# Reordered stores and sums of x, and the second pass's beta sums on VectorE, in a factorization-machine layer

**Profile.** The page is one execution under the profiler, slowest core; times in us unless marked ns, Lnnn a source line. Parts: engine busy times, 40 slices in busy tenths (PEclk is TensorE's granted clock), DMA queues, the critical chain, the costliest instruction groups (busy, mean ns, idle before and its releaser), DMA issues. The chain is left out here.

```text
span 800.5 us, 9817 instructions
## 1 busy us (share of the span) xinstructions
PE 776.9 (97%) x3382; PEld 635.8 (79%) x3382; DVE 557.1 (70%) x642; ACT 410.4 (51%) x564; POOL 374.2 (47%) x332
## 2 busy tenths in 40 slices
PE   8998999899999999999999999999999999997998
PEld 5876878678888888888888888888888888876886
DVE  6699457985766566666666765766577656688784
ACT  5464445465555555555546555655555544562330
POOL 0153256435553555465446545654555365523333
PEclk9999999999999999999999999999999999998999
DMA  8596764156633463456146614651663256449633
GB/s 337 190 404 252 270 202 160 36 203 243 211 119 109 165 219 112 141 186 229 37 145 211 211 33 156 233 183 30 226 218 119 59 209 216 162 176 347 221 138 143
DMA packets 66738, 145.35 MB, mean 182 GB/s; under 512 B 4864, under 2 KB 41728, under 8 KB 64384
## 3 DMA queue, kind: packets, MB, share of 16 engines
q1 hardware_dynamic: 66688, 144.72, 51.1%
HBM read 102.76 MB, written 41.94 MB: 181 GB/s over the span
## 5 line engine op out<-in xcount | busy, mean ns | idle before, releaser
L432 PE MATMUL bank<-t_hi,s_hi 128*128 128x512 f32 x1116 | 437.9, 392 | 18.3 <-DVE s_lo L736 6.6
L436 PE MATMUL bank<-t_lo,s_hi 128*128 128x512 f32 x1124 | 438.9, 390 | 0.2 <-DVE t_lo L675 0.2
L438 PE MATMUL bank<-t_hi,s_lo 128*128 128x512 f32 x1116 | 435.4, 390 | 0.0
L432 PEld LDWEIGHTS bank<-t_hi,s_hi 128*128 128x128 f32 x1116 | 210.5, 189 | 68.2 <-DVE s_lo L736 8.6
L436 PEld LDWEIGHTS bank<-t_lo,s_hi 128*128 128x128 f32 x1124 | 211.9, 189 | 44.1 <-DVE t_lo L675 0.7
L438 PEld LDWEIGHTS bank<-t_hi,s_lo 128*128 128x128 f32 x1116 | 210.4, 189 | 44.0
L910 POOL TENSOR_TENSOR r<-r 128x512 f32<-128x512 f32 x70 | 107.7, 1538 | 226.3 <-ACT r L591 226.3
L779 DVE TENSOR_REDUCE sums<-cs 128x128 f32<-128x1024 f32 x128 | 155.5, 1215 | 76.6 <-ACT cs L610 71.8
L763 DVE TENSOR_TENSOR cs<-bank,r 128x512 f32<-128x512 f32 x70 | 48.3, 691 | 90.7 <-PE bank L438 87.9
L914 POOL TENSOR_TENSOR cs<-r 128x512 f32<-128x512 f32 x70 | 91.1, 1301 | 27.4 <-issue 18.3
L873 POOL TENSOR_TENSOR t_lo_in<-t_lo_in 128x1024 f32<-128x1024 f32 x36 | 87.1, 2421 | 30.0 <-PE bank L438 29.7
(11 more groups left out here) (52 smaller groups left out, 352.4 us busy)
## 6 DMA issues: line engine op xcount, KB each, us to landing
s_hi<-s_hi_kept SPq DMA_DIRECT2D x30, 896.0 KB, 5.2
s_lo<-s_lo_kept SPq DMA_DIRECT2D x30, 896.0 KB, 6.9
t_lo_in<-beta_p SPq DMA_DIRECT2D x16, 1024.0 KB, 7.2
s_lo_in<-x_p SPq DMA_DIRECT2D x16, 512.0 KB, 4.5
acc_kept<-cs SPq DMA_DIRECT2D x16, 512.0 KB, 7.7
acc<-acc_kept SPq DMA_DIRECT2D x64, 128.0 KB, 5.4
acc_kept<-acc SPq DMA_DIRECT2D x64, 128.0 KB, 1.8
s_hi_kept<-s_hi SPq DMA_DIRECT2D x8, 896.0 KB, 3.7
```

Source lines behind the costliest of these rows:

```text
L432: nc.tensor.matmul(to, s_hi[:, slot, s_op, cols], hi[:, k, :], start=start, stop=False, skip_group_check=True)
L436: nc.tensor.matmul(to, s_hi[:, slot, s_op, cols], lo[:, k, :], start=False, stop=False, skip_group_check=True)
L438: return nc.tensor.matmul(to, s_lo[:, slot, s_op, cols], hi[:, k, :], start=False, stop=stop, skip_group_check=True)
```

**Old kernel.**

| what | before |
|---|---|
| time, median of 3 runs (lowest to highest) | 802.9 us (802.03 to 802.95) |
| profiled execution: its own time | 802.24 us |
| its span, granted TensorE clock | 800.5 us, 0.994 |
| TensorE busy | 776.9 us (97%), 3382 matmuls |
| VectorE, ScalarE, GpSimd busy | 557.1 us (70%), 410.4 us (51%), 374.2 us (47%) |
| idle of TensorE put down to VectorE's s_lo (L736) | 6.6 us in 4 waits |
| idle put down to VectorE's r (L853), the last pass's first additions | 5.5 us in 1 wait |
| idle put down to ScalarE's copy to r1 (L579) | 4.2 us in 5 waits |
| DMA s_lo_in<-x_p, 512 KB, issue to landing, median | 4.5 us |

**Computes.**

```python
# x: 2048 x 512, beta: 1024 x 8 x 512, W: 1024 x 512, b: 1024, all f32
s = jnp.einsum('bn,hln->bhl', x, beta)
ssq = jnp.einsum('bn,hln->bhl', x * x, beta * beta)
fm = 0.5 * jnp.sum(s * s - ssq, axis=-1)
linear_out = x @ W.T + b
return fm + linear_out
```

**Modification.** Three things change. SyncE issues the stores of the first two pairs' results ahead of the stores of split x, and the latter one group later. VectorE, not GpSimd, makes the four sums T1 to T4 of the second pass (pass 1). Two tables now say in which group x is summed and split: the two groups prepared in pass 1 and the first two of pass 9 are summed three groups ahead and split two groups ahead (before: two and one). In the first group of pass 9 the row sums of the group before come behind the additions that feed the products.

```diff
-KEPT = PREPARED[:PAIRS]
+SUMMED_IN = {g: g - 2 for g in PREPARED}
+SUMMED_IN.update({PAIRS + 6: PAIRS + 3, PAIRS + 7: PAIRS + 4, FIRST_Q: FIRST_Q - 3, FIRST_Q + 1: FIRST_Q - 2})
+SPLIT_IN = {g: g - 1 for g in PREPARED}
+SPLIT_IN.update({PAIRS + 6: PAIRS + 4, PAIRS + 7: PAIRS + 5, FIRST_Q: FIRST_Q - 2, FIRST_Q + 1: FIRST_Q - 1})
+def groups_for(table, g):
+    return [other for other in PREPARED if table[other] == g]
...
 # SyncE
-            store_s(2)
             sp.wait_ge(direct_made, 6)
             load_x(4)
+            store_v(0)
             sp.wait_ge(direct_made, 8)
             load_x(5)
-            store_v(0)
+            store_v(1)
+            store_s(2)
+            store_s(3)
             for g in range(DIRECT, FIRST_MAIN):
-                store_v(g - 1)
-                if g + 1 < FIRST_MAIN:
-                    store_s(g + 1)
+                if g > DIRECT:
+                    store_v(g - 1)
+                if g >= HALF:
+                    store_s(g)
                 if g + HALF < FIRST_MAIN:
...
 # ScalarE
-                if g + 2 >= FIRST_Q:
-                    square_x(g + 2)
+                for other in groups_for(SUMMED_IN, g):
+                    if other >= FIRST_Q:
+                        square_x(other)
                 take_c11(g)
                 for s in steps_in(g):
                     step(g // PAIRS + 1, s)
-                if g + 2 in PREPARED:
-                    split_s(g + 2)
+                for other in groups_for(SUMMED_IN, g):
+                    split_s(other)
...
 # VectorE
+            def sum_t(n, op, left, right):
+                nc.vector.tensor_tensor(t_at(n, op), t_at(n, left), t_at(n, right), ALU.subtract
+                                        ).then_inc(first_t_summed, 1)
+            def sum_step(s):
+                if s == 1:
+                    dve.wait_ge(right_loaded, 16)
+                    dve.wait_ge(direct_made, 4 * DIRECT)
+                    sum_t(1, T3, B22, B12)
+                elif s == 2:
+                    dve.wait_ge(left_loaded, 16)
+                    dve.wait_ge(first_t_summed, t_sum_place(1, T3))
+                    dve.wait_ge(beta_squared, 1)
+                    sum_t(1, T1, B12, B11)
+                elif s == 3:
+                    dve.wait_ge(first_t_summed, t_sum_place(1, T1))
+                    sum_t(1, T2, B22, T1)
+                elif s == 5:
+                    dve.wait_ge(first_t_summed, t_sum_place(1, T2))
+                    sum_t(1, T4, B21, T2)
...
-            for g in range(DIRECT, FIRST_Q + 1):
+            for g in range(DIRECT, FIRST_Q):
...
-                if g + 1 in PREPARED:
-                    split_s(g + 1)
+                for other in groups_for(SPLIT_IN, g):
+                    split_s(other)
                 add_r2(g)
-                if g + 2 in PREPARED:
-                    sum_s(g + 2)
+                if g < FIRST_MAIN:
+                    for s in steps_in(g):
+                        sum_step(s)
+                for other in groups_for(SUMMED_IN, g):
+                    sum_s(other)
                 add_c12(g)
             for g in range(FIRST_Q, GROUPS):
...
                 if i:
                     add_o21(g - 1)
-                if g + 1 < GROUPS:
-                    split_s(g + 1)
+                    for other in groups_for(SPLIT_IN, g):
+                        split_s(other)
+                else:
+                    add_c21(g - 1)
+                    for s in steps_in(g - 1):
+                        step(Q_PASS, s)
                 add_r2(g)
...
-                if g + 2 < GROUPS:
-                    sum_s(g + 2)
+                if i == 0:
+                    sum_rows(g - 1)
+                for other in groups_for(SUMMED_IN, g):
+                    sum_s(other)
...
 # GpSimd
             for g in range(DIRECT, FIRST_Q):
                 n = g // PAIRS
-                for s in steps_in(g):
-                    step(n + 1, s)
+                if n:
+                    for s in steps_in(g):
+                        step(n + 1, s)
```

More of the change, by code:

```diff
@@ L85, in t_sum_place @@
 def t_sum_place(n, op):
-    return 4 * max(n - 1, 0) + SUM_ORDER.index(op) + 1
+    return 4 * (n if n < 2 else n - 2) + SUM_ORDER.index(op) + 1
+def groups_for(table, g):
+    return [other for other in PREPARED if table[other] == g]
 def s_split_place(g):
@@ L517, in square_beta, with wait_summed @@
                 nc.scalar.activation(ub[:, :, :], t_at(n, SQUARED[j]), ACT.Square).then_inc(beta_squared, 1)
+            def wait_summed(n, op):
+                act.wait_ge(first_t_summed if n == 1 else t_summed, t_sum_place(n, op))
             def step(n, s):
@@ L526, in step @@
                         act.wait_ge(t_lo_ready, FIRST_SPLITS)
-                    act.wait_ge(t_summed, t_sum_place(n, T3))
+                    wait_summed(n, T3)
                     split_high(n, T3)
@@ L534, in step @@
                 elif s == 3:
-                    act.wait_ge(t_summed, t_sum_place(n, T1))
+                    wait_summed(n, T1)
                     split_high(n, T1)
@@ L541, in step @@
                 elif s == 5:
-                    act.wait_ge(t_summed, t_sum_place(n, T2))
+                    wait_summed(n, T2)
                     split_high(n, T2)
@@ L548, in step @@
                 else:
-                    act.wait_ge(t_summed, t_sum_place(n, T4))
+                    wait_summed(n, T4)
                     split_high(n, T4)
@@ L687, in sum_squares, with wait_summed @@
                     ub[:, :, :].rearrange("p k (h l) -> p k h l", l=L), AX_X, ALU.add).then_inc(q_summed, 1)
+            def sum_t(n, op, left, right):
[17 more added lines that the diff above has]
+                    sum_t(1, T4, B21, T2)
+            def wait_summed(n, op):
+                dve.wait_ge(first_t_summed if n == 1 else t_summed, t_sum_place(n, op))
             def step(n, s):
@@ L696, in step @@
                         sum_squares(n, 1)
-                    dve.wait_ge(t_summed, t_sum_place(n, T1))
+                    wait_summed(n, T1)
                     split_low(n, B11)
                 elif s == 3:
-                    dve.wait_ge(t_summed, t_sum_place(n, T2))
+                    wait_summed(n, T2)
                     split_low(n, T1)
@@ L706, in step @@
                 elif s == 5:
-                    dve.wait_ge(t_summed, t_sum_place(n, T4))
+                    wait_summed(n, T4)
                     split_low(n, T2)
@@ L742, in split_x @@
                                         as_f32(s_hi[:, pair, blocks, :]), ALU.subtract).then_inc(s_lo_ready, 1)
-            def sum_first(op, left, right):
-                nc.vector.tensor_tensor(t_at(0, op), t_at(0, left), t_at(0, right), ALU.subtract
-                                        ).then_inc(first_t_summed, 1)
             def add_r2(g):
@@ L805, in _ @@
             split_low(0, B22)
-            sum_first(T3, B22, B12)
+            sum_t(0, T3, B22, B12)
             dve.wait_ge(first_t_summed, t_sum_place(0, T3))
             dve.wait_ge(t_lo_ready, B12_SPLIT_PLACE)
-            sum_first(T1, B12, B11)
+            sum_t(0, T1, B12, B11)
             dve.wait_ge(first_t_summed, t_sum_place(0, T1))
-            sum_first(T2, B22, T1)
+            sum_t(0, T2, B22, T1)
             split_low(0, T1)
             dve.wait_ge(first_t_summed, t_sum_place(0, T2))
-            sum_first(T4, B21, T2)
+            sum_t(0, T4, B21, T2)
             split_low(0, T2)
@@ L829, in _ @@
                         step((g - 1) // PAIRS + 1, s)
-                if g == FIRST_Q:
-                    break
-                if g + 1 in PREPARED:
-                    split_s(g + 1)
+                for other in groups_for(SPLIT_IN, g):
+                    split_s(other)
                 add_r2(g)
-                if g + 2 in PREPARED:
-                    sum_s(g + 2)
+                if g < FIRST_MAIN:
[3 more added lines that the diff above has]
+                    sum_s(other)
                 add_c12(g)
@@ L878, in step @@
                     pool.wait_ge(right_loaded, 16 * n)
-                    if n == 1:
-                        pool.wait_ge(direct_made, 4 * DIRECT)
                     sum_t(n, T3, B22, B12)
```

**Effect.** The edit saved 0.91% of the run time.

| what | before | after |
|---|---|---|
| time, median of 4 runs (lowest to highest) | 802.76 us (802.03 to 802.95) | 795.17 us (794.72 to 796.32) |
| ratio to before, 95% interval | | 0.9909 (0.9892 to 0.9926) |
| profiled execution: its own time, its span | 802.24 us, 800.5 us | 796.32 us, 794.5 us |
| VectorE, GpSimd busy | 557.1 us, 374.2 us | 555.4 us, 366.8 us |
| DMA acc_kept<-cs, issue to landing, median | 7.7 us | 5.4 us |

The change takes 7.6 us off, 0.9%. The profiled execution after was the slowest of its four; its span is 6.0 us shorter than that of before.

What follows compares the result with a forecast made beforehand. TensorE was taken to bound the kernel. Gains of 3.3 + 5 + 3 = 11.3 us, less about 1 for the unseen, gave 802.9 - 10.3 = 792.6 us, range 787.5 to 799.5; faster 0.87, same 0.05, slower 0.08.

Steps and rivals of the forecast that it cites:

- their 8 us: Later passes: 5 of 8.7 us back at the last pass and 3 of 5.5 us back in the second.
- TensorE bounds the kernel, and the lost matmuls of a stretch measure what can be had.: Whole kernel: 0.2265 us per matmul, 88.3 per 20 us; 5.8, 5.5 and 8.7 us lost in three places, 20 us reachable.
- In the first pass VectorE is late beside GpSimd's beta additions; moving these gives most of 3.3 us.: First pass, 40 to 80 us: beta sums on VectorE end most of its slowdown; 3.3 of 5.8 us back, stores included.
- It named the stores in half a sentence: First pass: storing the result blocks ahead of s frees cs sooner; no separate size, within the 3.3 us.
- In the last pass the stall of 5.5 us on the first additions goes.: Last pass, first group: VectorE starts without split and row sums, r2 and first product come before about 719 us; stall goes.
- The sums of x now meet a late load, and a stall of 3 to 4 us comes up ahead of the last pass; 5 of 8.7 us back there, 3 of 5.5 us in the second pass.: Group before the last pass: x's late load delays ScalarE, new 3 to 4 us stall; in second pass it leaves 2.5 us.

**Why the prediction was right in its time, and wrong in where the time came from.**

The forecast was 792.6 us (787.5 to 799.5), faster; measured were 795.17 us against 802.76. The gain was 7.6 us where 10.3 had been forecast. That the sum came so near is luck in part: the first pass gave about twice the 3.3 us forecast for it, the later passes a small part of their 8 us, and the two errors offset each other.

**The main cause.** Most of the time came from one thing: in the first pass the stores of the first two pairs' results go out ahead of the stores of split x. With this alone in the kernel before (every other store, sum and addition where it was) it took 796.36 us, 6.4 us less than its before of 802.80. Before, ScalarE stood 5.4 us for the store that frees cs. As it works its list in order, its copies to r1 and its splits came late behind that, and TensorE stood 4.8 us between 20 and 100 us, 3.8 of them for the copies to r1; with the stores moved alone it stood for no engine there. The changed kernel with the stores in the old order took 798.83 us, 3.7 us more, and the wait was back with 5.6 us. That is still 3.6 us less than its before of 802.39: without the moved stores the other two parts give 3.6 us, beside them 1.2 to 1.4 us, so the shares do not add up.

The move also takes two loads of x out from behind the stores of s, for which VectorE had stood 2.4 us, and no run moves these loads by themselves. But in the trace before VectorE was done with that x at 38.97 us, and ScalarE would not have split it earlier than the 39.53 us of the changed kernel, so it is the wait at cs that set the pace. The Trainium skill, DMA: Bandwidth & Descriptors, Queues, rings and completion order, says that each DMA engine takes the descriptors of a ring in their order; the trace agrees, in that the first pair's two stores of results took 8.6 and 8.4 us to land behind 1792 KB of s and two loads of x, and 5.1 and 5.7 us behind one load of x.

**TensorE bounds the kernel, and the lost matmuls of a stretch measure what can be had.** Right, with the count read a little low: 0.2265 us per matmul in the undisturbed middle, in both profiles. But 20 us without a stand show 90 matmuls, not the 88.3 used, as one that reaches over the edge of a stretch counts in both. So the first pass was 29 short between 40 and 80 us, not 25.6, and is now 2 short; these 27 matmuls are 6.1 us, and by as much the two traces part between groups 2 and 5.

**In the first pass VectorE is late beside GpSimd's beta additions; moving these gives most of 3.3 us.** This step failed. The slow operations were real. Before, a GpSimd addition ran from 51.15 us for 2.58 us, and VectorE's addition from 51.39 us took 2.61, to within 0.3 us of GpSimd's end:

```profile
51.15 2.58 POOL L873 TENSOR_TENSOR t_lo_in<-t_lo_in 128x1024 f32<-128x1024 f32 x1
51.39 2.61 DVE L728 TENSOR_TENSOR s_lo_in<-s_lo_in 128x256 f32<-128x256 f32 x1
```

The Trainium skill, SBUF — State Buffer, Who interferes with whom, has it that a VectorE instruction with two inputs in SBUF and a GpSimd instruction that reads SBUF exclude each other for the whole instruction; the trace agrees, with these starts and lengths. But moving the beta sums off GpSimd was not what freed TensorE. With the beta sums back on GpSimd, and the rest of the change kept, the kernel took 795.22 us against 795.17, and its first pass had 180 matmuls from 40 to 80 us, as many as fit. Only with the stores left in their old order did the moved beta sums show a gain, 1.4 us by the traces. The sign was in the profile before: ScalarE's 5.4 us for a store of cs between 25 and 47 us, longer than any of its waits there for VectorE. The prediction read the waits of TensorE, which name ScalarE's copy to r1, and went on from there to VectorE, without asking what ScalarE had waited for first. It named the stores in half a sentence, without a price. So the stores were given a part of 3.3 us, without a figure, where alone they gave 6.2 to 6.4 us, and the beta sums the rest, where beside the new stores they gave nothing.

**In the last pass the stall of 5.5 us on the first additions goes.** Right: 0.8 us is left. In the kernel that lacks this part (only the first pass changed) it was 5.5 us as before.

**The sums of x now meet a late load, and a stall of 3 to 4 us comes up ahead of the last pass; 5 of 8.7 us back there, 3 of 5.5 us in the second pass.** The mechanism was right and its size wrong. The stall came, at 3.8 us, but the clock loss with it was left out of the sum: from 690 to 710 us the granted clock averaged 0.88 and TensorE did 64 matmuls, 26 short of 90, or 5.9 us. In the second pass the stall was 5.5 us with a clock of 0.83, where 2.5 us in all had been forecast to remain. What had been taken for independent waits is a chain that closes on itself: the row sums are late, so the store of acc is late, so the load of x queued behind it is late, so the sums of x are late, so ScalarE and with it the next row sums are late. Of the 8 us forecast for both passes, the changed kernel against the one with only the first pass changed shows 2.7 us by the medians (795.17 against 797.84 us, intervals that overlap) and 1.2 us by the spans. The same part added to the kernel with only the stores changed, with the beta sums on GpSimd in both, shows 1.3 us by the medians (795.22 against 796.57 us, intervals that overlap) and 1.3 us by the spans. With these loads issued ahead of the store of acc the kernel took 789.96 us, 5.2 us less than the changed kernel. So the position of the load, not the position of the sums alone, decides; against the changed kernel, its trace wins 2.0 us in the second pass and 3.9 us in the last. In the second pass 4.1 of the 5.5 us stay even so: VectorE comes to the sums late, and two of them are slow beside GpSimd.

**It stays open** how much the moved sums of x are worth by themselves, between nothing and 3 us. Why the beta sums on VectorE do help when the stores are in the old order (that trace is 1.4 us ahead of before at group 9) is open too. That a first pass in arrears has no slack left, and so feels every slow operation beside GpSimd, is an argument, not shown.

**What to carry to other kernels.**

When TensorE waits for a copy of another engine, follow that engine's own longest wait before blaming the busiest engine: here a wait of 5.4 us for a store stood behind it, and not VectorE, which was busy for 95% of the 40 us while TensorE stood and for 97% when it no longer did. In a queue that one engine issues in order, put first the stores that free a buffer soon needed, and put a load ahead of any store that has to wait for a result of the same group. Moving a computation earlier brings little unless the load that feeds it moves too.

**What the runs showed that was not expected.**

An engine can be nearly full without setting the time: VectorE was busy 38.8 of 40 us in the first pass after the change (19.97 of 20 us from 40 us on), and TensorE lost 0.3 us there. And the issue of a transfer can itself take long: before, SyncE's two loads of x right behind the stores of s took 2.27 us to issue at 29.25 us, where one took 0.38 us at 39.51 us, after SyncE had issued nothing for 3.3 us. What follows in the list is then late twice, once at the issue and once at the landing. What makes an issue slow was not tested.
